# Attention on TensorE: another order of projection, masks, split and mixed turn inside a step

### What is the reference?

```python
def attention(x, qkv_w, qkv_b, out_w, out_b):        # x: (32, 256, 128)
    qkv = x @ qkv_w.T + qkv_b
    q, k, v = jnp.split(qkv, 3, axis=-1)             # to (B, 16 heads, L, 8)
    ...
    att = jnp.einsum('bhqd,bhkd->bhqk', q, k) / np.sqrt(HEAD_DIM)
    att = jnp.where(causal[None, None], att, -jnp.inf)
    att = jax.nn.softmax(att, axis=-1)
    out = jnp.einsum('bhqk,bhkd->bhqd', att, v)
    ...
    return out @ out_w.T + out_b

x = _layernorm(x + attention(x, ...))
x = _layernorm(x + moe_forward(x, ...))              # 8 experts, the best 2 for each token
```

### What was edited?

In part 0 of a step the projection and the masks move ahead of the first half of the key products, and the split products ahead of the second half. In part 3 the turn of the mixed rows moves from behind the second half of the value products to ahead of it, and ScalarE copies the mixed rows ahead of the output of the value products. The instructions are the same ones, and no wait is added or dropped.

```diff
@@ ScalarE @@
+                    if g == 3 and has(b - 1):
+                        take_mixed(b - 1)
                     if g == 3 and has(b):
                         take_out(b, 0)
-                    if g == 3 and has(b - 1):
-                        take_mixed(b - 1)
@@ TensorE @@
                     elif has(sb_):
                         scores(sb_, h, range(GROUP))
+                    if g == 0 and has(b - 2):
+                        project(b - 2)
+                    if g == 0 and has(sb_) and has(b):
+                        causal((0, 1))
+                        causal((2, 3))
                     if has(b):
                         products(b, g, 0)
-                    if g == 0 and has(b - 2):
-                        project(b - 2)
-                    if has(sb_) and has(b):
+                    if g > 0 and has(sb_) and has(b):
                         causal((0, 1))
                         causal((2, 3))
+                    if g == 0 and has(b + 3):
+                        split_products(b + 3)
...
                     if has(b):
                         products(b, g, 1)
-                    if g == 0 and has(b + 3):
-                        split_products(b + 3)
+                    if g == 3 and has(b - 1):
+                        turn_mixed(b - 1)
...
                     if g == 3 and has(b):
                         weighted(b, 0, 1)
-                    if g == 3 and has(b - 1):
-                        turn_mixed(b - 1)
```

### What does the profiler show before the change?

The page is one execution under the profiler, slowest core; times in us unless marked ns, Lnnn a source line. Parts: engine busy times, 40 slices in busy tenths (PEclk is TensorE's granted clock), DMA queues, the critical chain, the costliest instruction groups (busy, mean ns, idle before and its releaser), DMA issues. The chain is left out here.

```text
span 937.7 us, 22289 instructions
## 1 busy us (share of the span) xinstructions
PE 793.7 (85%) x7657; PEld 609.1 (65%) x7658; DVE 591.5 (63%) x1478; ACT 496.2 (53%) x1150; POOL 551.2 (59%) x719
## 2 busy tenths in 40 slices
PE   5899999999999999998961478979898889879776
PEld 3566666666666666665641268979888888879722
DVE  4657767877777867778519945636455545555455
ACT  1367666766766666666557533324333334333347
POOL 6145455455455555556463067777777777777743
PEclk9699999999999999999795779979999989999989
DMA  5233333334334334334005911122112111212288
GB/s 177 90 117 115 122 119 108 128 119 128 112 115 130 113 112 131 112 112 134 11 9 200 168 46 52 53 53 54 51 53 55 53 52 53 54 52 53 52 262 279
DMA packets 71595, 93.96 MB, mean 100 GB/s; under 512 B 10336, under 2 KB 50016, under 8 KB 71232
## 3 DMA queue, kind: packets, MB, share of 16 engines
q1 hardware_dynamic: 62640, 74.21, 25.3%
q0 software_dynamic: 8704, 17.98, 7.4%
q10 hardware_dynamic: 144, 0.35, 0.1%
HBM read 56.26 MB, written 34.14 MB: 96 GB/s over the span
## 5 line engine op out<-in xcount | busy, mean ns | idle before, releaser
L235 POOL TENSOR_SCALAR_AFFINE_SELECT probs<-probs 128x512 f32<-128x512 f32 x256 | 162.4, 634 | 211.1 <-ACT probs L306 211.1
L306 ACT ACTIVATE probs<-ps_st 128x768 f32<-128x768 f32 x256 | 207.5, 810 | 119.7 <-PE ps_st L566 117.1
L369 DVE TENSOR_REDUCE neg_max<-ps_s 128x6 f32<-128x768 f32 x256 | 232.3, 947 | 57.0 <-PE ps_s L553 56.6
L1079 POOL DMA_INDIRECT xg<-x_rows,pairs x136 | 131.6, 968 | 79.8 <-POOLq L662 38.6
L1105 ACT ACTIVATE act_a<-ps_a 128x352 f32<-128x352 f32 x136 | 63.2, 465 | 208.2 <-PE ps_xy L1219 204.6
L1086 POOL DMA_INDIRECT picked_rows<-rows_out,pairs x136 | 134.1, 986 | 43.6 <-issue 36.9
L1143 DVE TENSOR_TENSOR x_low<-ps_xy,x_high 128x128 fp32r<-128x128 f32 x136 | 39.6, 291 | 161.4 <-ACT x_high L1113 160.4
L566 PE MATMUL ps_st<-dense 32*128 32x256 f32 (+1 forms) x1024 | 110.6, 294 | 6.8 <-DMA dense<-shift_t 3.6
L1214 PE MATMUL ps_xy<-w_sb,h_t 128*128 (+1 forms) x816 | 116.3, 280 | 0.0
L1214 PEld LDWEIGHTS ps_xy<-w_sb,h_t 128*128 128x128 f32 (+1 forms) x816 | 111.7, 197 | 0.1
L583 PE MATMUL ps_o<-probs,v_ext 128*32 128x256 f32 (+1 forms) x2048 | 111.2, 336 | 0.0
(11 more groups left out here) (181 smaller groups left out, 1425.3 us busy)
## 6 DMA issues: line engine op xcount, KB each, us to landing
dense_rows<-split SPq DMA_DIRECT2D x32, 512.0 KB, 2.7
dense<-dense_rows SPq DMA_DIRECT2D x64, 256.0 KB
dense<-dense_rows SPq DMA_DIRECT2D x64, 128.0 KB
pick<-picked_rows SPq DMA_DIRECT2D x16, 512.0 KB, 6.0
x_rows<-y_all SPq DMA_DIRECT2D x8, 520.0 KB, 7.4
xt_sb<-xt SPq DMA_DIRECT2D x32, 128.0 KB, 3.1
x_sb<-x SPq DMA_DIRECT2D x32, 128.0 KB, 2.4
out<-normal SPq DMA_DIRECT2D x16, 256.0 KB
```

Of the source, the lines that this page charges most:

```text
L235: last = pool.affine_select(out=part, in_=part, compare_op=ALU.is_ge, fill=0.0, base=0, pattern=[[0, 2 * BLOCKS], [1, P]], channel_multipl ...
L306: act.activation(probs[:, g, 2 * half:2 * half + 2, 0:L + P], ps_st[:, :, 0:L + P], ACT.Exp, scale=float(HEAD_DIM) ** -0.5).then_inc(exp_d ...
L369: v.tensor_reduce(out=neg_max[:, h * GROUP + j:h * GROUP + j + 2, :], in_=ps_s[:, j:j + 2, 0:L + P].rearrange("p b (c t) -> p b c t", t=P) ...
L1079: pool.indirect_dma_start(out=xg[:, s % ROWS_IN, :], out_offset=None, in_=x1_rows, in_offset=bass.IndirectOffsetOnAxis(ap=pairs[:, s, 0:1] ...
```

### How fast was the old version?

| | before |
|---|---|
| median of 3 runs | 945.5 us (942.69 to 946.07) |
| the profiled execution | 939.48 us, span 937.7 us |
| busy in the span | PE 85%, PEld 65%, DVE 63%, POOL 59%, ACT 53% |
| from 200 to 350 us, busy | PE 139.11, DVE 112.89, ACT 103.42, POOL 82.87 of 150 us |
| granted clock of TensorE from 200 to 350 us | 1.00 |

### What happened to the run time?

Slower: a run takes 0.83% more time than it did.

The changed kernel takes 950.09 us (median of 13 runs, 948.67 to 958.66), the kernel before 944.7 us (median of 13 runs, 938.42 to 946.48). The ratio is 1.0083, with a 95% interval from 1.0059 to 1.0106: slower by about eight tenths of a per cent. The interval is that of the ratio of the means (952.08 to 944.27 us, 7.8 us apart); the medians are 5.4 us apart. The changed kernel's runs fall in two groups, seven from 948.67 to 950.09 us and six from 953.8 to 958.66 us, and its median is the upper end of the first group. What parts the groups is not known.

The account below looks back on a forecast made before the run. TensorE was taken to set the attention's pace, at 13.76 us per step. A loss of 31 x 0.40 = 12.4 us less 4.9 us, about 7, was damped to 5, giving 950 us, range 938 to 959.

Parts of the forecast that it names:

- The main cause: Between group 0's second and group 1's first key product: with the split moved out, the 0.81 us exponential can't hide.
- The wait for the row maxima: Before the scores of group 1: maxima end 0.37 us earlier, so nearly all of TensorE's 0.46 us wait should go.
- The size of the exponential's wait: Group 1's first key product starts 4.20 us after group 0's scores start, before 3.95: 0.25 us lost per step.
- The mixed turn: Moved forward, it wants its rows at 314.53, but GpSimd ends them at 314.63: 0.15 us more per step.
- The sum of a step: Each attention step loses 0.40 us, over 31 steps 12.4 us.
- The late shift rows: First key product starts about 1.1 us later and hides them; they cost 3.6 us, part of about 5 us once.
- slack in TensorE or the transfers: Whole kernel: the net loss of about 7 us is damped where these have room, to say 5 us.
- The wait for the split parts: Before the turn of the heads: the 0.28 us wait (7.7 us in all) stays, as VectorE's chain moves with the masks.

### Why was the prediction right, and where its terms were off?

The forecast was slower, 950 us, between 938 and 959 us. It came out at 950.09 us against 944.7 us.

**The main cause.** The change empties the gap between the second key product of group 0 and the first of group 1. Both write the same two banks, so an exponential of 0.81 us must run between them. Before, the split products and the scores stood in that gap, on TensorE and ScalarE so:

```profile
135.73 0.44 PE L566 MATMUL ps_st<-dense 32*128 32x256 f32 x4
...
136.10 1.13 PE L495 MATMUL ps_m<-xt_sb,wqkv_sb 128*128 128x256 f32 x4
136.21 0.81 ACT L306 ACTIVATE probs<-ps_st 128x768 f32<-128x768 f32 x1 [0.66 <-PE ps_st L566]
...
137.69 0.46 PE L548 MATMUL ps_s<-dense 32*128 32x256 f32 x8 [0.46 <-DVE neg_max L369]
...
137.98 0.39 PE L566 MATMUL ps_st<-dense 32*128 32x256 f32 x4
```

The exponential ended at 137.02, 0.96 us before the next key product. After the change only the scores stand in the gap, and TensorE waits 0.37 us for ScalarE in each step. With this exponential cut to a third of its columns (0.81 to 0.38 us; the rest of its work left out) the changed kernel took 935.11 us, with a step of 13.73 in place of 14.17 us; the same cut in the kernel before took 940.38 us (943.67 us without it), with its step of 13.77 us unmoved. So the length of this exponential makes all of the changed order's loss, and in the old order it costs the steady steps nothing.

**The wait for the row maxima.** It was said that the maxima would end 0.37 us earlier and nearly all of TensorE's wait of 0.46 us per step would go. As idle time it went, from 15.3 to 0.3 us in all. But the maxima ended only 0.23 us earlier, 3.37 us after the start of the scores of group 0 in place of 3.60 us, and the scores of group 1 still follow them by 0.06 us, so the scores too came only 0.23 us earlier. A wait of 15 us was removed and the kernel got slower. The old wait was not what covered the exponential, which had ended 0.67 us before the wait did. The split products covered it: without any wait the next key product would have come at about 136.10 + 1.06 + 0.28 = 137.44 us, an estimate from the rows, and the exponential ended at 137.02.

**The size of the exponential's wait.** It was reckoned that the key product of group 1 would start 4.20 us after the scores of group 0, in place of 3.95 us. It started at 4.26. The chain was right, and its terms were off by a few hundredths each: 0.37 us in place of 0.28 us from the scores to the projection, 0.57 in place of 0.54 us from there to the masks, and 1.06 in place of 1.13 us from the split to the next key product. The loss was 0.31 us per step, not 0.25.

**The mixed turn.** It was reckoned to lose 0.15 us per step because GpSimd's rows would come 0.10 us late, with 0.05 us of signal. The mechanism was right and the term was mis-sized. With the mixed turn moved alone, the kernel took 941.97 us, ratio 1.0006, and a step grew by 0.04 us. The rows were read from a step (the turn at 315.32 us) in which GpSimd ended them 0.69 us before the old place of the turn; that comes once in eight steps, and in the others it was 0.83 to 0.89 us. The signal was taken too short: after the change the turn starts 0.14 to 0.15 us behind the end of the rows in every step from 78 to 465 us, and just so with the mixed turn moved alone. So GpSimd sets the start of the turn in each step. In most steps that costs about 0.07 us, 0.44 us from the key product to the turn (135.22 to 135.66) in place of 0.37 us, and the value products behind the turn give 0.03 us back (0.34 in place of 0.37 us). Once in eight it is 0.62 us, as here on TensorE and GpSimd after the change:

```profile
205.95 0.62 POOL L227 TENSOR_TENSOR heads<-raw,rsum 128x256 f32<-128x256 f32 x1
206.09 0.45 PE L566 MATMUL ps_st<-dense 32*128 32x256 f32 x4
...
206.71 0.41 PE L520 MATMUL ps_m<-cst,heads 128*128 128x128 f32 x2 [0.18 <-POOL heads L227]
```

What the forecast also left out is what the mixed turn is for. With projection, masks and split moved and the mixed turn left where it was, the kernel took 959.09 us and the projection waited 0.18 us in each step for its input. In the whole change that wait does not arise.

**The sum of a step.** Forecast was 0.40 us more, measured 0.40 to 0.41 us (13.76 or 13.77 to 14.17). That is partly luck, as one term was too small and one too large: 0.31 for the exponential and 0.04 for the mixed turn leave 0.05 us, which is the stretch from the key product of group 1 to the turn of the heads: 142.51 - 137.98 = 4.53 us before, 145.63 - 141.05 = 4.58 us after. After a wait TensorE went on to the masks 0.37 us behind the key product (141.05 to 141.42); in an unbroken stream it was 0.32 us (144.20 to 144.52).

**The late shift rows.** It was said that the later first key product would hide them, for about 5 us in all together with mixed rows copied late. Before, 26 steps took 363.20 us, which is 5.2 us more than 26 steps of 13.77; after, they took 369.10, which is 0.7 us more than 26 steps of 14.17. So 4.5 us were won there, and no wait for shift rows is left. With projection and masks put back behind the key product, 2.6 us of such waits returned.

**From the step to the time.** The steps of the traces give 31 x 0.40 - 4.5 = 7.9 us. The forecast had 12.4 - 4.9 = 7.5 us and then took it down to 5 us for slack in TensorE or the transfers, without a price for it. No run shows such slack: the step grew by the full 0.40 us. The means of the runs are 7.8 us apart, as the undamped sum has it, and the medians 5.4 us. So the last microseconds of the agreement between 950 and 950.09 us are luck; with 7.5 us kept the forecast would have been 953 us, still in its range.

**The wait for the split parts** was expected to stay and did (7.7 us before, 8.0 us after): VectorE makes them behind the maxima of group 1, whose masks still follow the first key product of group 1 (0.32 us behind it before, 0.37 us after).

### What carries over to other kernels?

When two products share a buffer and another engine must empty it between them, count for each such gap how much work stands in it, and compare that with the time until the buffer is empty. Here that was about 1.35 us from the start of one key product to the next (0.45 of matmuls, 0.81 of exponential, 0.03 and 0.06 of signals). Before, about 1.7 us of TensorE's work stood there (key product 0.37, split 1.06, scores 0.28), after only about 0.65 us. Moving work out of such a gap costs what it uncovers, even where the move removes a longer wait elsewhere; add up the chain from one fixed point to the next in both orders, and take the later of the two ends. And read handover times from several steps before one of them goes into a sum, as a pipeline with work that comes every few steps has steps of more than one kind: here the step that was read was the one in eight.

### What did the runs show that was not expected?

TensorE's next instruction comes later after the scores when it is the projection than when it is a key product: 0.37 us (136.79 to 137.16) against 0.28 us (134.03 to 134.31 before). The scores and the key products use 32 rows of the array, the projection all 128. The weight loads before (first line) and after (second line):

```profile
134.25 0.30 PEld L566 LDWEIGHTS ps_st<-dense 32*128 32x128 f32 x4
137.16 0.53 PEld L527 LDWEIGHTS ps_m<-wo_sb,heads_t 128*128 128x128 f32 x4
```

The key product's begins 0.22 us behind the start of the scores, while they run (134.03 to 134.48), the projection's 0.37 us behind it. The Trainium skill, "TensorE: Matmul & The Clock Gate", section "The mechanism", says that a weight load overlaps matmuls in flight only when it goes to other row groups; the trace fits that, but no run here separates it from other reasons.

The new order is the better one as soon as the exponential is short: with the exponential cut in both, the changed order took 935.11 us and the old one 940.38 us, each beside the same runs of the kernel before (943.67 us). The steady step is then 13.73 against 13.77 us, and the mean of 26 steps 13.76 against 13.97 us, so nearly all of that gain is the shift rows that no longer come late.
